# A graph layer on one core: the window table is read at the head of each group, TensorE branches before it waits, and the first edge block's matmuls come last

## The chip, the core and the metric

One NeuronCore of a Trainium2 chip runs the whole program. It has a matrix engine (TensorE, PE in the profile), a vector engine (VectorE, DVE), an activation engine (ScalarE, ACT), a general engine (GpSimd, POOL) and an engine that mostly issues DMAs (SyncE, SP). Each takes its own instructions in order, and they meet through semaphores. A name with a q behind it (DVEq, PEldq) is the engine's sequencer: register, branch, wait and DMA-issuing work, during which the engine itself may be idle or busy. The metric is device time in microseconds, lower is better.

## The reference

```
agg = jax.ops.segment_sum(x[src], dst, num_segments=50000)   # 25000 edges, sorted by dst
h = x + agg                                                  # 50000 x 512, float32
h = jax.nn.relu(h @ W1 + b1)                                 # W1, W2: 512 x 512
h = jax.nn.relu(h @ W2 + b2)
out = layernorm(x + h)                                       # along the 512 columns
```

`dst` is drawn as 50000 times the square of a uniform number, so the low nodes receive many edges and the high nodes few.

## The kernel before

The 50000 nodes are cut into 98 groups of 512 nodes (97 full ones and a rest). A group has two sides of 256 nodes (s = 0 and 1). The edges, sorted by destination, are read in windows of 128. Each side has at least one window, the base window. If its edges reach further, it has further windows: the first goes through a set of buffers called even, the next through a set called odd, and then even and odd take turns in a loop.

For one window SP loads the 128 index pairs (`side_*_rec`), POOL gathers 128 rows of x (`side_*_gath`), ACT rounds them to `side_*_hi`, and DVE makes a one-hot matrix (`side_*_local`, then `side_*_onehot`) and the remainder `side_*_lo`. PE then adds gathered rows times one-hot into `ps_hT`, four 128x256 matmuls for hi and four for lo. ACT seeds `ps_hT` with the transposed x of the group beforehand, and afterwards ACT and DVE drain it to `hT_hi` and `hT_lo`.

On PE a group g is: the first product (`ps_g` from `hT_*` and `w_*`, four quarters m = 0 to 3 of 12 matmuls), the aggregation `aggregate(0, g+1)` of side 0 of the next group, three tiles of the second product (12 matmuls each), `aggregate(1, g+1)` for side 1 behind the third tile, and the fourth tile. So an aggregation always runs one group ahead of the products that use it. DVE makes `hid_lo` for each quarter, places the base and the first further window of both sides between the quarters, and places the odd and later windows of side 0 behind the fourth quarter (`rest_further`), those of side 1 behind the residual of the third tile. ACT has the same pattern.

How many further windows a side has is not known when the program is built. DVE works out a table, `uses_row`, at the start; every engine then reads it while it runs, with a register load (`table`, L236), and branches on what it read. `first_further` (L249 to 253) reads two numbers, c0 and c1, and does the even window if c1 > c0. `rest_further` (L255 to 265) reads f0 and f1, does nothing unless f1 > f0, and reads two more numbers inside. All five engines call both, for both sides of every group.

In `aggregate` PE first waits for the base window and adds its hi half, then comes to the even window and to the odd loop with their own waits, and adds the lo half of the base window last, which signals that the side is complete (`agg_done`).

Of the kernel before, what the change touches and what calls it, by code (L numbers as in the profile page):

```python
# [8 lines left out]
I32 = mybir.dt.int32  # L9
ALU = mybir.AluOpType  # L10
# [3 lines left out]
P = 128  # L14
TILES = 4
UNITS = 2
# [55 lines left out]
def gnn_layer(nc, x, xT, edges, W1, b1, W2, b2, consts, edge_no, in_piece, out):  # L72
# [13 lines left out]
    with ctx:  # L86
        def sb(name, shape, dt=F32):
            return ctx.enter_context(nc.sbuf_tensor(name, shape, dt))
# [33 lines left out]
        uses_row = sb("uses_row", [1, 3 * UNITS * P], I32)  # L122

        w_hi = sb("w_hi", [P, 2, K, D], F32R)
        w_lo = sb("w_lo", [P, 2, K, D], F32R)
# [66 lines left out]
        hT_seeded = sem("hT_seeded")  # L192
# [45 lines left out]
        def even_uses(eng, s, g):  # L238
            return table(eng, 0, s, g), table(eng, 0, s, g + 1)

        def odd_uses(eng, s, g):
            return table(eng, 1, s, g), table(eng, 1, s, g + 1)

# [26 lines left out]
        def _(sp):  # L270
# [63 lines left out]
            def load_windows(g):  # L334
                for s in range(UNITS):
                    load_window(s, g)(sides[s].base, g, 0)
                if isinstance(g, int) and g == 0:
                    sp.wait_ge(table_ready, 2)
                for s in range(UNITS):
                    first_further(sp, s, g, load_window(s, g))  # L340
                for s in range(UNITS):
                    rest_further(sp, s, g, load_window(s, g))

            load_xT(0)
            sp.wait_ge(table_ready, 1)
# [16 lines left out]
        def _(pool):  # L362
# [56 lines left out]
                nc.gpsimd.tensor_scalar(shift[0:r, 0:n], t, -1.0, 0.0, ALU.mult, ALU.add).then_inc(norm_ready, 1)  # L419

            def gather_group(g, factors=True):
                for s in range(UNITS):
                    gather(sides[s].base, g)
                    first_further(pool, s, g, gather)
                if factors:
                    norm_factors(g - 2, FULL)
                for s in range(UNITS):
                    rest_further(pool, s, g, gather)

            gather_group(0, factors=False)  # L430
            gather_group(1, factors=False)
# [8 lines left out]
        def _(act):  # L440
# [68 lines left out]
            def first_windows(s, g):  # L509
                split_hi(sides[s].base, g)  # L510
                first_further(act, s, g, split_hi)

            def body(g, shape, then, after, first_group=False):
                hidden(g, shape, 0)
                if not first_group:
                    seed_g2(g, 2)
                if then:
                    first_windows(0, g + 1)
                hidden(g, shape, 1)
                if not first_group:  # L520
                    seed_g2(g, 0)
                if then:
                    first_windows(1, g + 1)
                hidden(g, shape, 2)
                hidden(g, shape, 3)
                if then:
                    rest_further(act, 0, g + 1, split_hi)
                    drain_hT(0, g + 1)
                    seed_hT(1, g + 1)
                if not first_group:  # L530
                    normalise(g - 1, FULL, (0, 1))
                if shape[1] == TILES:
                    seed_g2(g, 3)
                if not first_group:
                    normalise(g - 1, FULL, (2, 3))
                if then:
                    rest_further(act, 1, g + 1, split_hi)
# [9 lines left out]
                seed_g2(0, t)  # L547
            seed_hT(0, 0)
            act.wait_ge(table_ready, 2)
            first_windows(0, 0)  # L550
            first_windows(1, 0)
            rest_further(act, 0, 0, split_hi)
            drain_hT(0, 0)
            seed_hT(1, 0)
            rest_further(act, 1, 0, split_hi)
            drain_hT(1, 0)
            seed_hT(0, 1)
            for_groups(act, body)
# [6 lines left out]
        def _(dve):  # L565
# [69 lines left out]
            U = UNITS * P  # L635
# [7 lines left out]
            dve.wait_ge(turned, 1)  # L643
            nc.vector.tensor_copy(uses_col[:, :], ps_g2[0][:, 0:2 * UNITS]).then_inc(turned_read, 1)
            dve.wait_ge(rowed, 1)
            step(nc.vector.tensor_copy(uses_row[0:1, 0:2 * U], ps_g2[1][0:1, :]))
            nc.vector.tensor_tensor(uses_row[0:1, 2 * U:3 * U], uses_row[0:1, 0:U], uses_row[0:1, U:2 * U],
                                    ALU.subtract).then_inc(table_ready, 1)
# [20 lines left out]

                return work  # L670

            def first_windows(s, g):
                place(s, g)(sides[s].base, g)
                first_further(dve, s, g, place(s, g))

            def drain_hT(s, g):

# [39 lines left out]
                                                ALU.add).then_inc(norm_step, 1)  # L717

            def body(g, shape, then, after, first_group=False):
                hidden(g, shape, 0)  # L720
                if then:
                    first_windows(0, g + 1)
                hidden(g, shape, 1)
                if then:
                    first_windows(1, g + 1)
                hidden(g, shape, 2)
                hidden(g, shape, 3)
                if then:
                    rest_further(dve, 0, g + 1, place(0, g + 1))
                    drain_hT(0, g + 1)  # L730
                residual(g, shape, 0)
                statistics(g, shape, 0)
                residual(g, shape, 1)
                statistics(g, shape, 1)
                mean_and_variance(g, shape, 0)
                mean_and_variance(g, shape, 1)
                residual(g, shape, 2)
                if then:
                    rest_further(dve, 1, g + 1, place(1, g + 1))
# [8 lines left out]
            first_windows(0, 0)  # L748
            first_windows(1, 0)
            rest_further(dve, 0, 0, place(0, 0))  # L750
            drain_hT(0, 0)
            rest_further(dve, 1, 0, place(1, 0))
            drain_hT(1, 0)
            for_groups(dve, body)

# [2 lines left out]
        def _(pe):  # L758
# [43 lines left out]
            def further_window(w, use, window=0):  # L802
                pe.wait_ge(w.onehot_ready, use + 2)
                pe.wait_ge(w.lo_ready, use + 2)
                onto_hT(w.hi, w.onehot)
                onto_hT(w.lo, w.onehot).then_inc(w.agg_done, 1)
# [12 lines left out]
            def first_product(g, shape, m):  # L819
# [22 lines left out]
                last.then_inc(g2_done, 1)  # L842

            def body(g, shape, then, after, first_group=False):
                for m in range(K):
                    first_product(g, shape, m)
                if then:
                    aggregate(0, g + 1)
                second_product(g, shape, 0)
                second_product(g, shape, 1)  # L850
                second_product(g, shape, 2)
                if then:
                    aggregate(1, g + 1)
                second_product(g, shape, 3)

            aggregate(0, 0)
            aggregate(1, 0)
            for_groups(pe, body)


# [41 lines left out]
```

## Time and profile before

| | |
|---|---|
| median of 3 runs | 2647.22 us (2646.26 to 2647.89) |
| the profiled execution's own time | 2646.83 us |
| its span, first to last instruction | 2645.0 us |
| PE busy | 2525.4 us, 95% of the span |
| ACT, DVE, POOL busy | 1560.9, 1446.5, 573.7 us |
| mean granted clock of TensorE | 0.972 |

The profiled execution is 0.4 us faster than the median, and 1.8 us of its time lie outside its span. The granted clock of a stretch is the share of TensorE's full rate that it was given: 1.00 is 2.4 GHz and 0.50 is 1.2 GHz. "Busy" of PE is modelled with a pipelined tail, so neighbouring matmuls overlap in it; what counts is the distance between starts.

### The profile page before, as it was taken

What the parts mean: (1) busy time and instruction counts of PE and PEld (TensorE: products, weight loads), DVE (VectorE), ACT (ScalarE), POOL (GpSimd) and SP (SyncE); (2) the same over time, 40 slices, a digit from 0 to 9 for tenths busy, and PEclk for the clock granted to TensorE, in tenths of its full rate; (3) what the DMA queues carried; (4) which work ended last, traced back from release to release, by engine and by line L of the source; (5) the groups of instructions that cost most, each with busy time, mean ns of one, the idle gap of its engine ahead of it and who ended that gap; (6) DMA issues with size and microseconds to landing.
All of it is one profiled execution on the core that took longest, in us unless ns stands there. A gap on an engine that the chain in (4) does not pass through costs nothing.

```text
span 2645.0 us, 62600 instructions
## 1 busy us (share of the span) xinstructions
PE 2525.4 (95%) x11786; PEld 2085.6 (79%) x11787; DVE 1446.5 (55%) x2972; ACT 1560.9 (59%) x2649; POOL 573.7 (22%) x994
## 2 busy tenths in 40 slices
PE   4588889999999999999999999999999999999997
PEld 3576678888888888888888888888888888888886
DVE  4344455656556555555555555555555555555554
ACT  2234456666666666666666666666666666666664
POOL 3222122222222222221121121112112111211211
PEclk6788899999999999999999999999999999999999
DMA  4344335454545445344434434444443444344342
GB/s 126 95 131 134 123 135 186 132 186 135 183 134 176 160 147 178 129 153 167 144 137 167 158 132 154 167 144 138 163 161 133 150 167 150 134 160 167 132 146 74
DMA packets 187084, 389.06 MB, mean 147 GB/s; under 512 B 54392, under 2 KB 54392, under 8 KB 174496
## 3 DMA queue, kind: packets, MB, share of 16 engines
q1 hardware_dynamic: 111888, 209.23, 22.9%
q0 software_dynamic: 23600, 77.12, 10.3%
q10 hardware_dynamic: 51568, 102.41, 10.3%
q8 instruction: 8, 0.13, 0.0%
q14 instruction: 20, 0.16, 0.0%
HBM read 286.53 MB, written 102.86 MB: 147 GB/s over the span
## 4 chain that ended last, share of the span: by engine, by line
PE 93%; DMA 2%; DVEq 1%; issue 1%; DVE 1%; ACT 1%; SPq 0%; ACTq 0%; POOLq 0%; POOL 0%
PE ps_g L787 83%; PE ps_hT L787 10%; DMA side_odd_gath<-in_x,side_odd_rec 1%; DVEq L236 1%; DMA side_odd_rec<-by_dst 1%; DVE side_odd_lo L667 0%; ACT side_odd_hi L453 0%; DMA following<-in_edges 0%; ACTq L236 0%; PE ps_g L768 0%; SPq L236 0%; ACT ps_g L483 0%; SPq L330 0%; DVE side_odd_local L660 0%; PE ps_g L778 0%
## 5 line engine op out<-in xcount | busy, mean ns | idle before, releaser
L787 PE MATMUL ps_g<-w_hi,hid_hi 128*128 128x512 f32 x1564 | 625.1, 400 | 0.0
L787 PE MATMUL ps_g<-hT_hi,w_hi 128*128 128x512 f32 x1568 | 620.3, 396 | 1.4 <-DVE hT_lo L681 1.4
L787 PE MATMUL ps_g<-w_hi,hid_lo 128*128 128x512 f32 x1564 | 620.7, 397 | 0.0
L787 PE MATMUL ps_g<-hT_hi,w_lo 128*128 128x512 f32 x1568 | 620.7, 396 | 0.0
L787 PE MATMUL ps_g<-hT_lo,w_hi 128*128 128x512 f32 x1568 | 619.7, 395 | 0.0
L787 PE MATMUL ps_g<-w_lo,hid_hi 128*128 128x512 f32 x1564 | 618.6, 396 | 0.0
L482 ACT ACTIVATE hid_hi<-ps_g,b_col 128x512 fp32r<-128x512 f32 x392 | 269.4, 687 | 488.8 <-PE ps_g L787 488.7
L687 DVE TENSOR_TENSOR hid_lo<-ps_g,hid_hi 128x512 fp32r<-128x512 f32 x392 | 269.9, 689 | 443.4 <-ACT ps_g L483 443.4
L472 ACT CAST hT_hi<-ps_hT 128x512 fp32r<-128x512 f32 x392 | 210.6, 589 | 328.1 <-PE ps_hT L787 312.4
L697 DVE SCALAR_TENSOR_TENSOR rows<-ps_g,rows 128x512 f32 (+1 forms) x391 | 269.7, 690 | 233.7 <-PE ps_g L787 198.3
L681 DVE TENSOR_TENSOR hT_lo<-ps_hT,hT_hi 128x512 fp32r<-128x512 f32 x392 | 252.6, 686 | 261.0 <-ACT hT_hi L472 261.0
L413 POOL TENSOR_TENSOR inv_std<-var_eps,minus_half 128x4 f32<-128x4 f32 x98 | 102.0, 1040 | 1265.3 <-DVE var_eps L716 1265.3
L787 PEld LDWEIGHTS ps_g<-w_hi,hid_lo 128*128 128x128 f32 x1564 | 295.7, 189 | 74.1
L787 PEld LDWEIGHTS ps_g<-hT_hi,w_hi 128*128 128x128 f32 x1568 | 295.2, 188 | 72.7 <-DVE hT_lo L681 1.7
L787 PEld LDWEIGHTS ps_g<-hT_lo,w_hi 128*128 128x128 f32 x1568 | 295.3, 188 | 71.3
L787 PEld LDWEIGHTS ps_g<-hT_hi,w_lo 128*128 128x128 f32 x1568 | 295.1, 188 | 71.2
L787 PEld LDWEIGHTS ps_g<-w_lo,hid_hi 128*128 128x128 f32 x1564 | 296.9, 190 | 63.2
L787 PEld LDWEIGHTS ps_g<-w_hi,hid_hi 128*128 128x128 f32 x1564 | 296.9, 190 | 61.4
L395 POOL DMA_INDIRECT side_base_gath<-in_x,side_base_rec x196 | 211.5, 1079 | 468.5 <-issue 446.1
L463 ACT COPY ps_hT<-xT_in 128x512 f32 (+1 forms) x392 | 221.4, 591 | 141.6 <-DVE hT_lo L681 141.6
L498 ACT ACTIVATE rows<-rows,shift,inv_std (+1 forms) x391 | 296.2, 805 | 10.0 <-POOL shift L419 10.0
L704 DVE BATCH_NORM_STATS2 stats<-rows 128x6 f32 (+1 forms) x391 | 270.4, 692 | 42.9 <-DVE rows L697 4.3
(84 smaller groups left out, 2176.4 us busy)
## 6 DMA issues: line engine op xcount, KB each, us to landing
xT_in<-in_xT SPq DMA_DIRECT2D x98, 1024.0 KB, 7.3
rows<-in_x SPq DMA_DIRECT2D x97, 1024.0 KB, 5.4
out<-rows ACTq DMA_DIRECT2D x97, 1024.0 KB, 4.7
side_base_rec<-by_dst SPq DMA_DIRECT2D x196, 1.0 KB, 1.7
side_base_gath<-in_x,side_base_rec POOLq DMA_INDIRECT x196, 3.5
rows<-in_W SPq DMA_DIRECT2D x2, 1024.0 KB, 9.1
side_even_rec<-by_dst SPq DMA_DIRECT2D x77, 1.0 KB, 1.7
side_even_gath<-in_x,side_even_rec POOLq DMA_INDIRECT x77, 5.6
```

The lines of the kernel that those rows point to most:

```text
L236: return eng.value_load(uses_row[0:1, bass.ds(g + at, 1)], min_val=0, max_val=1 << 20)
L395: nc.gpsimd.indirect_dma_start(out=w.gath[:, :], out_offset=None, in_=x, in_offset=bass.IndirectOffsetOnAxis(ap=w.rec[:, 0:1], axis=0), bo ...
L413: link(1, nc.gpsimd.tensor_tensor(y, v, minus_half[0:r, 0:n], ALU.pow))
L463: nc.scalar.copy(ps_hT[i][:, :], xT_in[:, xT_slot(g, 2 * i, 2), s * UNIT:(s + 1) * UNIT]).then_inc(hT_seeded, 1)
L472: nc.scalar.copy(hT_hi[:, 2 * i:2 * i + 2, s * UNIT:(s + 1) * UNIT], ps_hT[i][:, :]).then_inc(hT_hi_ready, 1)
L482: nc.scalar.activation(hid_hi[:, m, 0:c], b[:, 0:c], ACT.Relu, bias=b1_col[:, m:m + 1])
L498: nc.scalar.activation(y, y, ACT.Identity, bias=shift[0:r, j:j + 1], scale=inv_std[0:r, j:j + 1]).then_inc(normed, 1)
L681: nc.vector.tensor_tensor(hT_lo[:, at[0], at[1]], ps_hT[i][:, :].rearrange("p (k n) -> p k n", k=2), hT_hi[:, at[0], at[1]].bitcast(F32), ...
L687: nc.vector.tensor_tensor(hid_lo[:, m, 0:c], ps_g1[BANK_OF[m]][:, 0:c], hid_hi[:, m, 0:c].bitcast(F32), ALU.subtract).then_inc(hid_lo_read ...
L697: nc.vector.scalar_tensor_tensor(y, ps_g2[BANK_OF[t]][0:r, :], 0.0, y, ALU.max, ALU.add).then_inc(g2_read, 1)
L704: nc.vector.bn_stats(stats[0:r, t, :], rows[0:r, slot(g, t), :]).then_inc(res_step, 1)
L787: return nc.tensor.matmul(out_, a, b, start=start, stop=stop, skip_group_check=True)
```

## The change

The table gets a fourth part: the number of further windows of each side, even plus odd uses, made by one more DVE operation at the start. At the head of each group every engine loads this number for both sides (`further_windows`, two loads), and `first_further` and `rest_further` branch on these registers. `first_further` then loads one number, inside its branch, in place of two before it. `rest_further` has the loads of f0 and f1 inside its branch. On PE `aggregate` does the even and odd windows first, if there are any, in one branch that stands ahead of the waits for the base window, and then both halves of the base window.

```
-        def first_further(eng, s, g, work):
-            c0, c1 = even_uses(eng, s, g)
-            with eng.If(c1 > c0):
-                work(sides[s].even, c0, 1)
-        def rest_further(eng, s, g, work):
-            f0, f1 = odd_uses(eng, s, g)
-            with eng.If(f1 > f0):
+        def further_windows(eng, g):
+            return [table(eng, 3, s, g) for s in range(UNITS)]
+        def first_further(eng, s, g, n, work):
+            with eng.If(n[s] > 0):
+                work(sides[s].even, table(eng, 0, s, g), 1)
+        def rest_further(eng, s, g, n, work):
+            with eng.If(n[s] > 1):
+                f0, f1 = odd_uses(eng, s, g)
                 lead = table(eng, 2, s, g) + 1
                 c1 = table(eng, 0, s, g + 1)
                 with eng.Fori(f0, f1) as f:
...
             dve.wait_ge(rowed, 1)
+            nc.vector.tensor_tensor(uses_row[0:1, 3 * U:4 * U], uses[0:1, 0:U], uses[0:1, U:2 * U], ALU.add)
...
-            def aggregate(s, g):
+            def aggregate(s, g, n):
...
+                with pe.If(n[s] > 0):
+                    pe.wait_ge(hT_seeded, (g * UNITS + s + 1) * 2)
+                    further_window(sides[s].even, table(pe, 0, s, g), 1)
+                    rest_further(pe, s, g, n, further_window)
                 w = sides[s].base
                 pe.wait_ge(hT_seeded, (g * UNITS + s + 1) * 2)
                 pe.wait_ge(w.onehot_ready, g + 2)
                 pe.wait_ge(w.lo_ready, g + 2)
                 onto_hT(w.hi, w.onehot)
-                first_further(pe, s, g, further_window)
-                rest_further(pe, s, g, further_window)
                 onto_hT(w.lo, w.onehot).then_inc(w.agg_done, 1)
...
             def body(g, shape, then, after, first_group=False):
+                if then:
+                    n = further_windows(pe, g + 1)
                 for m in range(K):
                     first_product(g, shape, m)
                 if then:
-                    aggregate(0, g + 1)
+                    aggregate(0, g + 1, n)
```

The bodies of DVE and ACT get the same two loads at their head; those of SP and POOL at the head of `load_windows` and `gather_group`.

On PE the beginning of an aggregation reads as follows in the order before; the matmuls are on L787, the loads on L236.

```order
L787 MATMUL ps_hT<-side_base_onehot,side_base_hi 128x256 x4
L236 TENSOR_LOAD uses_row
L236 ISA x2
L236 TENSOR_LOAD uses_row
L236 ISA x2
L252 COMPARE_AND_BRANCH
L803 REGISTER_ALU
L787 MATMUL ps_hT<-side_even_onehot,side_even_hi 128x256 x4
L787 MATMUL ps_hT<-side_even_onehot,side_even_lo 128x256 x4
L252 UNCONDITIONAL_BRANCH
```

In the order of the change the same engine and place begin with the branch (its matmuls are on L796, its branches on L819 and L257):

```order
L819 COMPARE_AND_BRANCH
L236 TENSOR_LOAD uses_row
L236 ISA x2
L814 REGISTER_ALU
L796 MATMUL ps_hT<-side_even_onehot,side_even_hi 128x256 x4
L796 MATMUL ps_hT<-side_even_onehot,side_even_lo 128x256 x4
L257 COMPARE_AND_BRANCH
```

The four base hi matmuls have left the head of the aggregation, and one load stands where two stood.

The end of an aggregation on PE, from the odd window on, in the order before:

```order
L787 MATMUL ps_hT<-side_odd_onehot,side_odd_hi 128x256 x4
L787 MATMUL ps_hT<-side_odd_onehot,side_odd_lo 128x256 x4
L263 ISA
L263 COMPARE_AND_BRANCH
L803 REGISTER_ALU
L787 MATMUL ps_hT<-side_even_onehot,side_even_hi 128x256 x4
L787 MATMUL ps_hT<-side_even_onehot,side_even_lo 128x256 x4
L263 UNCONDITIONAL_BRANCH
L261 REGISTER_ALU
L261 COMPARE_AND_BRANCH
L258 UNCONDITIONAL_BRANCH
L787 MATMUL ps_hT<-side_base_onehot,side_base_lo 128x256 x4
```

And in the order of the change, the last rows of the same piece:

```order
L796 MATMUL ps_hT<-side_even_onehot,side_even_lo 128x256 x4
L263 UNCONDITIONAL_BRANCH
L261 REGISTER_ALU
L261 COMPARE_AND_BRANCH
L257 UNCONDITIONAL_BRANCH
L796 MATMUL ps_hT<-side_base_onehot,side_base_hi 128x256 x4
L796 MATMUL ps_hT<-side_base_onehot,side_base_lo 128x256 x4
```

Behind the last further window there were four matmuls, now there are eight.

On DVE, between the last `hid_lo` of a group and the first operation of side 0's odd window, the order before has:

```order
L687 TENSOR_TENSOR hid_lo<-ps_g_0,hid_hi 128x512
L236 TENSOR_LOAD uses_row
L236 ISA x2
L236 TENSOR_LOAD uses_row
L236 ISA x2
L258 COMPARE_AND_BRANCH
L236 TENSOR_LOAD uses_row
L236 ISA x2
L236 TENSOR_LOAD uses_row
L236 ISA x2
```

The order of the change has there:

```order
L693 TENSOR_TENSOR hid_lo<-ps_g_0,hid_hi 128x512
L257 COMPARE_AND_BRANCH
L236 TENSOR_LOAD uses_row
L236 ISA x2
L236 TENSOR_LOAD uses_row
L236 ISA x2
L236 TENSOR_LOAD uses_row
L236 ISA x2
L236 TENSOR_LOAD uses_row
L236 ISA x2
```

The branch moved ahead of the loads; where it leads into the odd loop, four loads are executed in both orders.

## Rows read from the trace of the kernel before

**Rows 1.** The page: busy time, and the chain that ended last by engine.

```profile
PE 2525.4 (95%) x11786; PEld 2085.6 (79%) x11787; DVE 1446.5 (55%) x2972; ACT 1560.9 (59%) x2649; POOL 573.7 (22%) x994
...
PE 93%; DMA 2%; DVEq 1%; issue 1%; DVE 1%; ACT 1%; SPq 0%; ACTq 0%; POOLq 0%; POOL 0%
```

**Rows 2.** Stretches: length, busy PE, PEld, DVE, ACT, POOL, clock, DMA share, GB/s.

```profile
106.57:120.90 14.33, 12.93 (x60) 10.52 (x60) 7.67 (x18) 9.27 (x16) 3.80 (x4) 1.00 0.35 92
120.90:352.32 231.42, 184.53 (x841) 156.32 (x842) 103.77 (x229) 95.78 (x163) 54.79 (x75) 0.87 0.39 128
352.32:2636.00 2283.68, 2278.81 (x10688) 1877.04 (x10687) 1297.30 (x2629) 1430.83 (x2433) 484.57 (x878) 1.00 0.44 151
295.74:301.26 5.52, 5.52 (x19) 4.94 (x20) 1.29 (x2) 2.14 (x5) 2.78 (x3) 0.50 0.61 177
312.96:314.62 1.66, 1.66 (x13) 1.66 (x14) 0.00 (x0) 0.00 (x0) 0.00 (x0) 1.00 0.04 1
```

**Rows 3.** What PE waited for: us in total, times, longest.

```profile
PE ps_hT L787 <- DVE side_odd_lo L667: 77.8, 21, 7.0
```

**Rows 4.** PE in time, sides 0 and 1 of one group: start, length, operation, idle before.

```profile
289.89 0.63 PE L787 MATMUL ps_hT<-side_base_onehot,side_base_hi 128*128 128x256 f32 x4
...
295.74 1.19 PE L787 MATMUL ps_hT<-side_odd_onehot,side_odd_hi 128*128 128x256 f32 x4 [4.28 <-DVE side_odd_lo L667]
296.73 1.05 PE L787 MATMUL ps_hT<-side_odd_onehot,side_odd_lo 128*128 128x256 f32 x4
297.58 1.05 PE L787 MATMUL ps_hT<-side_base_onehot,side_base_lo 128*128 128x256 f32 x4
308.12 0.63 PE L787 MATMUL ps_hT<-side_base_onehot,side_base_hi 128*128 128x256 f32 x4
...
312.96 0.71 PE L787 MATMUL ps_hT<-side_odd_onehot,side_odd_hi 128*128 128x256 f32 x4 [3.26 <-DVE side_odd_lo L667]
```

**Rows 5.** DVE in time, before the odd windows of the same group.

```profile
291.36 0.69 DVE L687 TENSOR_TENSOR hid_lo<-ps_g,hid_hi 128x512 fp32r<-128x512 f32 x1 [0.27 <-ACT ps_g L483]
294.44 0.16 DVE L660 TENSOR_TENSOR side_odd_local<-side_odd_rec,const 128x1 f32<-128x1 int32 x1 [2.39 <-issue]
...
308.54 0.69 DVE L697 SCALAR_TENSOR_TENSOR rows<-ps_g,rows 128x512 f32 x1 [0.93 <-PE ps_g L787]
311.66 0.16 DVE L660 TENSOR_TENSOR side_odd_local<-side_odd_rec,const 128x1 f32<-128x1 int32 x1 [2.44 <-issue]
```

**Rows 6.** The chain that ended last: start, length, what; six aggregations' last runs.

```profile
74.31 4.64 PE ps_hT L787 x20
103.67 2.91 PE ps_hT L787 x12
...
231.58 1.76 PE ps_hT L787 x12
254.53 2.90 PE ps_hT L787 x12
...
350.65 1.67 PE ps_hT L787 x12
...
366.38 1.88 PE ps_hT L787 x16
```

**Rows 7.** The chain at the start: DVE making the table, SP reading it.

```profile
15.33 0.28 DVE further L638
...
20.69 0.42 DVE uses_row L647
21.13 0.27 SPq L236
...
29.59 0.20 SPq L330
```

**Rows 8.** Table loads of DVE: count, ns min/median/max.

```profile
L236 DVEq TENSOR_LOAD <-uses_row x812: 297/305/322, 29.8 to 2612.5; - x163
```

**Rows 9.** Around 1000 us, from PE's and DVE's timelines.

```profile
1005.42 0.39 PE L787 MATMUL ps_g<-hT_hi,w_hi 128*128 128x512 f32 x1
...
1003.48 1.29 DVE L681 TENSOR_TENSOR hT_lo<-ps_hT,hT_hi 128x512 fp32r<-128x512 f32 x2 [1.65 <-ACT hT_hi L472]
...
1009.69 0.69 DVE L687 TENSOR_TENSOR hid_lo<-ps_g,hid_hi 128x512 fp32r<-128x512 f32 x1 [1.79 <-ACT ps_g L483]
...
1012.92 0.69 DVE L667 TENSOR_TENSOR side_even_lo<-side_even_gath,side_even_hi 128x512 fp32r<-128x512 f32 x1
...
1016.66 0.63 PE L787 MATMUL ps_hT<-side_base_onehot,side_base_hi 128*128 128x256 f32 x4
```

**Rows 10.** PE's sequencer at the end of that loop pass.

```profile
L221 PEldq COMPARE_BRANCH  x1: 214/214/214, 1002.0 to 1002.0; - x1
```

More of the change, by code:

```diff
@@ L121, in gnn_layer @@
         uses_col = sb("uses_col", [P, 2 * UNITS])
-        uses_row = sb("uses_row", [1, 3 * UNITS * P], I32)
+        uses_row = sb("uses_row", [1, 4 * UNITS * P], I32)
         w_hi = sb("w_hi", [P, 2, K, D], F32R)
@@ L236, in table @@
             return eng.value_load(uses_row[0:1, bass.ds(g + at, 1)], min_val=0, max_val=1 << 20)
-        def even_uses(eng, s, g):
-            return table(eng, 0, s, g), table(eng, 0, s, g + 1)
         def odd_uses(eng, s, g):
@@ L338, in load_windows @@
                     sp.wait_ge(table_ready, 2)
+                n = further_windows(sp, g)
                 for s in range(UNITS):
-                    first_further(sp, s, g, load_window(s, g))
+                    first_further(sp, s, g, n, load_window(s, g))
                 for s in range(UNITS):
-                    rest_further(sp, s, g, load_window(s, g))
+                    rest_further(sp, s, g, n, load_window(s, g))
             load_xT(0)
@@ L421, in gather_group @@
             def gather_group(g, factors=True):
+                n = further_windows(pool, g)
                 for s in range(UNITS):
                     gather(sides[s].base, g)
-                    first_further(pool, s, g, gather)
+                    first_further(pool, s, g, n, gather)
                 if factors:
@@ L507, in store, with first_windows @@
                               rows[0:r, bass.ds((g % RING) * TILES, n), :]).then_inc(stored, 16)
-            def first_windows(s, g):
+            def first_windows(s, g, n):
                 split_hi(sides[s].base, g)
-                first_further(act, s, g, split_hi)
+                first_further(act, s, g, n, split_hi)
             def body(g, shape, then, after, first_group=False):
+                if then:
+                    n = further_windows(act, g + 1)
                 hidden(g, shape, 0)
@@ L517, in body @@
                 if then:
-                    first_windows(0, g + 1)
+                    first_windows(0, g + 1, n)
                 hidden(g, shape, 1)
@@ L522, in body @@
                 if then:
-                    first_windows(1, g + 1)
+                    first_windows(1, g + 1, n)
                 hidden(g, shape, 2)
@@ L526, in body @@
                 if then:
-                    rest_further(act, 0, g + 1, split_hi)
+                    rest_further(act, 0, g + 1, n, split_hi)
                     drain_hT(0, g + 1)
@@ L536, in body @@
                 if then:
-                    rest_further(act, 1, g + 1, split_hi)
+                    rest_further(act, 1, g + 1, n, split_hi)
                     drain_hT(1, g + 1)
@@ L549, in _ @@
             act.wait_ge(table_ready, 2)
-            first_windows(0, 0)
-            first_windows(1, 0)
-            rest_further(act, 0, 0, split_hi)
+            n = further_windows(act, 0)
+            first_windows(0, 0, n)
+            first_windows(1, 0, n)
+            rest_further(act, 0, 0, n, split_hi)
             drain_hT(0, 0)
             seed_hT(1, 0)
-            rest_further(act, 1, 0, split_hi)
+            rest_further(act, 1, 0, n, split_hi)
             drain_hT(1, 0)
@@ L670, in place, with first_windows @@
                 return work
-            def first_windows(s, g):
+            def first_windows(s, g, n):
                 place(s, g)(sides[s].base, g)
-                first_further(dve, s, g, place(s, g))
+                first_further(dve, s, g, n, place(s, g))
             def drain_hT(s, g):
@@ L719, in body @@
             def body(g, shape, then, after, first_group=False):
+                if then:
+                    n = further_windows(dve, g + 1)
                 hidden(g, shape, 0)
                 if then:
-                    first_windows(0, g + 1)
+                    first_windows(0, g + 1, n)
                 hidden(g, shape, 1)
                 if then:
-                    first_windows(1, g + 1)
+                    first_windows(1, g + 1, n)
                 hidden(g, shape, 2)
@@ L728, in body @@
                 if then:
-                    rest_further(dve, 0, g + 1, place(0, g + 1))
+                    rest_further(dve, 0, g + 1, n, place(0, g + 1))
                     drain_hT(0, g + 1)
@@ L738, in body @@
                 if then:
-                    rest_further(dve, 1, g + 1, place(1, g + 1))
+                    rest_further(dve, 1, g + 1, n, place(1, g + 1))
                     drain_hT(1, g + 1)
@@ L747, in _ @@
             dve.wait_ge(zeroed, 2 + 3 * UNITS)
-            first_windows(0, 0)
-            first_windows(1, 0)
-            rest_further(dve, 0, 0, place(0, 0))
+            n = further_windows(dve, 0)
+            first_windows(0, 0, n)
+            first_windows(1, 0, n)
+            rest_further(dve, 0, 0, n, place(0, 0))
             drain_hT(0, 0)
-            rest_further(dve, 1, 0, place(1, 0))
+            rest_further(dve, 1, 0, n, place(1, 0))
             drain_hT(1, 0)
@@ L800, in onto_hT, with further_window @@
                 return last
[L802 to L806, printed above, removed]
-            def aggregate(s, g):
+            def aggregate(s, g, n):
+                def further_window(w, use, window=0):
+                    pe.wait_ge(w.onehot_ready, use + 2)
+                    pe.wait_ge(w.lo_ready, use + 2)
+                    onto_hT(w.hi, w.onehot)
+                    onto_hT(w.lo, w.onehot).then_inc(w.agg_done, 1)
+                with pe.If(n[s] > 0):
+                    pe.wait_ge(hT_seeded, (g * UNITS + s + 1) * 2)
+                    further_window(sides[s].even, table(pe, 0, s, g), 1)
+                    rest_further(pe, s, g, n, further_window)
                 w = sides[s].base
@@ L844, in body @@
             def body(g, shape, then, after, first_group=False):
+                if then:
+                    n = further_windows(pe, g + 1)
                 for m in range(K):
@@ L852, in body @@
                 if then:
-                    aggregate(1, g + 1)
+                    aggregate(1, g + 1, n)
                 second_product(g, shape, 3)
-            aggregate(0, 0)
-            aggregate(1, 0)
+            n = further_windows(pe, 0)
+            aggregate(0, 0, n)
+            aggregate(1, 0, n)
             for_groups(pe, body)
```

2 lines of the change are left out of this document (1 added, 1 removed).

## The prediction

> **What bounds the kernel now.** I read the page first. PE is busy for 95% of the span and makes 93% of the chain that ended last [rows 1], so the question is where PE is not fed. The table of stretches answers it: from 352 us to 2636 us PE is busy in 2278.81 of 2283.68 us (a few matmul records are missing from the trace) at clock 1.00, and between 121 and 352 us it is busy in 184.53 of 231.42 us at a mean clock of 0.87 [rows 2]. Whatever the change does to loads and branches can then only count before 352 us, unless it makes PE wait in the long saturated part, where it has no wait to lose.
>
> PE's waits name the cause of the early loss: 77.8 us in 21 waits for `side_odd_lo`, the remainder of an odd window, made by DVE [rows 3]. Only low nodes have so many edges that a side needs an odd window. The chain shows the last of these aggregations at 350.65 us; the one at 366.38 has sixteen matmuls (base and even window) and no wait ahead [rows 6]. There are 14 aggregations that end behind such a wait, both sides of seven groups, and the chain passes through all 14.
>
> One group shows the mechanism. PE ends the first product, runs the base hi matmuls at 289.89 and the even window, then stands still for 4.28 us until `side_odd_lo` is there, runs the odd window at 295.74 and the base lo at 297.58 [rows 4]. DVE starts its last `hid_lo` at 291.36, 0.27 us after it fell idle, because it waits for ACT, which waits for PE's first product. Then the odd window's first operation starts at 294.44, with 2.39 us of "issue" before it: the four table loads [rows 5]. Side 1 is alike: base hi at 308.12, a residual that waits for PE's third tile at 308.54, four loads, the odd window's first operation at 311.66, PE's odd matmuls at 312.96 after 3.26 us idle [rows 4, 5]. So the time at which `side_odd_lo` comes is fixed by the end of PE's products plus a chain on ACT and DVE. It doesn't depend on the base hi matmuls, which run inside the shadow of that chain.
>
> **The change, part by part.**
>
> *The base hi matmuls move behind the wait.* The release stays where it is, so four matmuls leave a shadow that cost nothing and stand behind it, ahead of `agg_done` and of the next product. At the full clock sixteen such matmuls take 1.88 us [rows 6], 0.117 each, so four cost 0.47. At the half clock the pair 4.64 for twenty and 2.91 for twelve [rows 6] gives 0.216 each, 0.86 for four. Of the 14 aggregations eight run at half clock all through (2.90 to 2.91 for twelve matmuls, or 4.61 to 4.64 for twenty; three of the eight are in rows 6), the others wholly or partly at the full one (1.76 and 1.67 in rows 6). The sum is 8 x 0.86 + 6 x 0.47 = 9.7 us. The bounds are 14 x 0.47 = 6.6 and 14 x 0.86 = 12.0.
>
> *The clock.* PE will be idle 0.47 us longer before each of these, 4.75 us instead of 4.28 and 3.73 instead of 3.26. A wait of 4.28 us was followed by half clock from 295.74 to 301.26, and one of 3.26 us by 1.00 [rows 2, 4]. No row has a wait of 3.7 us in this state, so its price lies between nothing (as after 3.26) and what 5.5 us at half clock lose, 2.8 us (as after 4.28). Six of the 14 waits are of the shorter kind with full or part clock behind them: 0 to 16 us by the far end. 3.73 is nearer to 3.26 than to 4.28, and most of the six already had some half clock, so I take 1.5 us in all and keep up to 8 for the range.
>
> The Trainium skill, "TensorE: Matmul & The Clock Gate", section "HAM oscillation — how this bites in real kernels", tells of a kernel in which every wait for data puts TensorE back to half rate, and every return costs again. This trace agrees for the 4.28 us wait and not for the one of 3.26 us; read strictly it would put half rate behind all 14 waits, which is the third rival below.
>
> *Loads in the odd path.* This is the part that could pay. DVE's loads there are on the path; one load alone is 0.305 us and with its register work about 0.7 (2.39 idle and 0.69 of `hid_lo` over four) [rows 5, 8]. But the order shows four loads between the last `hid_lo` and the odd window in both kernels; the branch only comes first. Gain: 0, and at most a few hundredths from a branch that doesn't wait for a value just loaded. Both ends for this are 0 and -0.1 us for each of 14.
>
> *Loads in the even path and in sides with none.* One load less inside, two at the head of the group more. On DVE the last `hid_lo` waits for ACT (0.27 idle) [rows 5], so DVE being earlier there moves nothing. The two head loads, about 1.4 us, fall into DVE's wait for the first quarter, 1.79 us of idle at 1009.69 [rows 9]. Cost 0; without that cover DVE's next work would be 1.4 us late, and the even remainder, ready at 1013.61, has 3.05 us until PE takes that side at 1016.66 [rows 9]. That margin also covers the new order, in which PE waits for the even window ahead of the base one.
>
> *Head loads on PE.* At 1002.0 PE's sequencer was at the loop's end [rows 10], while the array came to the next first product at 1005.42 [rows 9]: 3.4 us ahead. Two loads of some 0.7 end near 1003.8, before `hT_lo`, for which that product waits anyway, is complete at 1004.77 [rows 9]. Cost 0, with 1 us to spare to that wait. The Trainium skill, "Advanced Engine Details and Errata", section "Engine Queue Depths", gives TensorE a queue of 64 against 8 for VectorE; by it the sum is the same, and the trace agrees as far as the 3.4 us go.
>
> *The start.* The added DVE operation on 1 x 256 numbers stands ahead of the table's release. Its like takes 0.28 (`further`) to 0.42 (`uses_row`) [rows 7]: +0.3 us. SP then executes eight loads from 21.13 to its first odd record's DMA at 29.59 [rows 7], and eight again in the new order (two, one, one, four): 0.
>
> The sum is 9.7 + 1.5 + 0.3 = 11.5 us on the profiled execution's 2646.8, which is 2658.3; the median of the runs is 0.4 above that execution, so 2658.7, rounded to 2658.5. The likeliest case itself reaches from 6.6 + 0.3 = 6.9 us more (2654) to 12.0 + 8 + 0.3 = 20.3 more (2667).
>
> **The rivals.** What this measurement can tell from no change is about 0.2%, 5.3 us.
>
> 1. *No change, 2649.* The waits shrink as the work moves, so that only the first groups pay. For it: DVE and ACT have less to load in the even path. Against it: the releasing chain starts at PE's own product end [rows 5] and has the same instructions. It needs at least half of 11.5 us to come back. 0.08.
>
> 2. *Faster, 2641.* If DVE, not ACT, were what holds the last `hid_lo`, the two loads saved in the even path would arrive at PE in each odd aggregation of side 0 and in part of side 1: 1.4 us times 12 is 17 us less, against 11.5 more, so 5.5 less. It decides where DVE's idle time before that `hid_lo` is nothing; it is 0.27 us [rows 5]. 0.06.
>
> 3. *Slower by the clock, 2668.* Half rate follows every one of the 14 waits. Then all moved matmuls cost 12.0 us and the shorter waits lose some more, 9 us in sum: 21 more. For it are the 4.28 us waits, against it the full clock after 3.26 us [rows 2, 4]. 0.08.
>
> 4. *Slower by PE's head loads, 2720 or more.* If the sequencer weren't ahead, up to 0.7 us in each of 97 groups would be seen in the saturated part: 68 us. Against it stand the 3.4 us of lead [rows 9, 10]. 0.02.
>
> The forecast has 0.76. **The numbers.** Faster by over 0.2% is rival 2 (0.06). Within 0.2% is rival 1 and a little of the forecast's low side (0.10). Slower is the rest (0.84). The range from 2651 to 2667 leaves out rivals 2 and 4, part of rival 1 and most of rival 3.
>
> **What the profile of the change would show.** PE's waits for `side_odd_lo` stay 21 or 22 but total about 77.8 + 14 x 0.47 = 84 us or more; a side 0 wait reads about 4.75 and a side 1 wait about 3.7. The last run of an aggregation has 16 matmuls (or 24) where it had 12 (or 20), 3.4 to 3.8 us at half clock. DVE's "issue" before the odd window stays near 2.4 us. The last odd aggregation ends near 363 instead of 352 us, and the length from there to the end is the same within 1 us. I would be wrong if DVE's issue gap shrank, if the saturated part changed its length, or if the half-rate stretches behind side 1's waits grew to the length of side 0's.

## The result, and the profile after

The changed kernel is slower. Its median is 2656.34 us (7 runs, 2655.15 to 2658.93) against 2647.55 us of the kernel before (7 runs, 2641.37 to 2651.94), a ratio of 1.0035 with a 95% interval of 1.0023 to 1.0047, or 6 to 12 us. The forecast was 2658.5 us with a range from 2651 to 2667. The profiled execution of the change is its longest run, 2658.93 us with a span of 2657.2.

PE's waits in the profile after, in total, times and longest, answer to [rows 3]:

```profile
PE ps_hT L796 <- DVE side_odd_lo L673: 86.0, 22, 7.0
PE ps_hT L773 <- DVE n_falls L590: 9.9, 1, 9.9
```

The waits for `side_odd_lo` grew by 8.2 us, of which one more counted wait is a part. The second line is PE's first wait of the run, for a count that DVE makes from the edge list. The profile before has for it:

```profile
PE ps_hT L764 <- DVE n_falls L585: 7.5, 1, 7.5
```

So 2.4 us of the difference between the two profiled spans were lost before anything that the change touches.

One group on PE in the profile after, start, length, operation and idle before, answers to [rows 4]:

```profile
296.89 0.64 PE L796 MATMUL ps_hT<-side_even_onehot,side_even_lo 128*128 128x256 f32 x4
302.36 1.19 PE L796 MATMUL ps_hT<-side_odd_onehot,side_odd_hi 128*128 128x256 f32 x4 [4.83 <-DVE side_odd_lo L673]
303.35 1.05 PE L796 MATMUL ps_hT<-side_odd_onehot,side_odd_lo 128*128 128x256 f32 x4
304.20 1.05 PE L796 MATMUL ps_hT<-side_base_onehot,side_base_hi 128*128 128x256 f32 x4
305.06 1.05 PE L796 MATMUL ps_hT<-side_base_onehot,side_base_lo 128*128 128x256 f32 x4
...
319.67 0.71 PE L796 MATMUL ps_hT<-side_odd_onehot,side_odd_hi 128*128 128x256 f32 x4 [3.82 <-DVE side_odd_lo L673]
```

The base hi matmuls now stand at 304.20, behind the wait. The waits are 4.83 and 3.82 us where they were 4.28 and 3.26. The four matmuls' 0.47 us make most of that, and there are some 0.1 us more.

DVE in the same group, ahead of the odd windows, answers to [rows 5]:

```profile
297.89 0.69 DVE L693 TENSOR_TENSOR hid_lo<-ps_g,hid_hi 128x512 fp32r<-128x512 f32 x1 [1.67 <-ACT ps_g L485]
301.06 0.16 DVE L666 TENSOR_TENSOR side_odd_local<-side_odd_rec,const 128x1 f32<-128x1 int32 x1 [2.48 <-issue]
...
318.38 0.16 DVE L666 TENSOR_TENSOR side_odd_local<-side_odd_rec,const 128x1 f32<-128x1 int32 x1 [2.54 <-issue]
```

The loads saved in the even path are real: DVE now idles 1.67 us instead of 0.27 before its last `hid_lo`. They bought nothing, since ACT still ends that wait. The issue time before the odd window, the only place on PE's path where a load counts here, went from 2.39 and 2.44 to 2.48 and 2.54 us. With the branch moved ahead of four unchanged loads that stretch is 0.1 us longer, not shorter.

The chain, start, length and what, answers to [rows 6]:

```profile
238.55 3.66 PE ps_hT L796 x16
262.03 3.40 PE ps_hT L796 x16
...
360.53 3.02 PE ps_hT L796 x16
```

Every run behind a wait is four matmuls longer, and the short ones of side 1 grew most, from 1.76 to 3.66 and from 1.67 to 3.02 us. That is more than four matmuls cost at any clock (0.86 us at half rate), so the old matmuls of these runs were slowed too. The stretches (length, busy times, clock) answer to [rows 2]:

```profile
302.36:306.82 4.46, 4.46 (x19) 4.27 (x20) 0.05 (x1) 0.67 (x2) 3.55 (x4) 0.50 0.54 127
363.55:2648.36 2284.81, 2279.77 (x10689) 1878.02 (x10687) 1296.17 (x2629) 1422.60 (x2433) 489.94 (x878) 1.00 0.44 151
319.67:322.77 3.10, 3.10 (x17) 3.10 (x18) 0.00 (x0) 0.00 (x0) 0.00 (x0) 0.63 0.21 66
```

The first line shows that half rate behind the wait of 4.83 us lasted until 306.82. From the last odd aggregation on, the profile after takes 2657.2 - 363.55 = 2293.7 us to its end and the profile before took 2645.0 - 352.32 = 2292.7. So of a difference of 12.2 us in span, 1 lies in the saturated part, 2.4 in the first wait, and the rest between, among the 14 waits. The 1 us isn't the head loads: by the same count e1 below, which has none of them, takes 2293.9 us, and e2, which has them all, 2292.6.

To tell idle time from half rate, take the stretch from the end of the second of the 14 aggregations to the end of the last, in which every kernel without added matmuls runs the same 901 recorded matmuls. First the profile before, then the profile after:

```profile
106.57:352.32 245.75, 197.45 (x901) 166.84 (x902) 111.44 (x246) 105.05 (x179) 58.59 (x79) 0.87 0.39 126
110.34:363.55 253.21, 198.51 (x901) 169.31 (x902) 111.31 (x246) 105.00 (x179) 60.50 (x78) 0.87 0.38 121
```

The stretch grew by 7.5 us. PE's idle time in it (length less busy) grew by 6.4, from 48.3 to 54.7, and its busy time by 1.1, which with the same matmuls is a slower clock.

### The profile page after: what moved, and what is told of

It reads as the page before. It is cut to its first block, busy times and chain, and to the rows that moved or that the text cites. A ratio compares the mean times of both kernels' runs of the same rounds, so it can differ in the third digit from the quotient of the medians.

```text
span 2657.2 us, 52762 instructions
## 1 busy us (share of the span) xinstructions
PE 2527.2 (95%) x11786; PEld 2089.4 (79%) x11787; DVE 1445.8 (54%) x2973; ACT 1552.7 (58%) x2649; POOL 580.8 (22%) x994
## 4 chain that ended last, share of the span: by engine, by line
PE 93%; DMA 2%; DVEq 1%; issue 1%; DVE 1%; ACT 1%; SPq 0%; ACTq 0%; POOLq 0%; POOL 0%
PE ps_g L796 83%; PE ps_hT L796 10%; DMA side_odd_gath<-in_x,side_odd_rec 1%; DVEq L236 1%; DMA side_odd_rec<-by_dst 1%; DVE side_odd_lo L673 0%; DMA following<-in_edges 0%; ACT side_odd_hi L455 0%; ACTq L236 0%; PE ps_g L777 0%; ACT ps_g L485 0%; SPq L236 0%; SPq L330 0%; DVE side_odd_local L666 0%; DVE side_odd_onehot L670 0%
## 5 line engine op out<-in xcount | busy, mean ns | idle before, releaser
L796 PE MATMUL ps_g<-hT_hi,w_hi 128*128 128x512 f32 x1568 | 621.0, 396 | 1.4 <-DVE hT_lo L687 1.4
L796 PE MATMUL ps_g<-w_hi,hid_hi 128*128 128x512 f32 x1564 | 622.2, 398 | 0.0
L796 PE MATMUL ps_g<-hT_hi,w_lo 128*128 128x512 f32 x1568 | 621.3, 396 | 0.0
L796 PE MATMUL ps_g<-hT_lo,w_hi 128*128 128x512 f32 x1568 | 620.4, 396 | 0.0
L796 PE MATMUL ps_g<-w_hi,hid_lo 128*128 128x512 f32 x1564 | 617.8, 395 | 0.0
L796 PE MATMUL ps_g<-w_lo,hid_hi 128*128 128x512 f32 x1564 | 616.2, 394 | 0.0
L796 PEld LDWEIGHTS ps_g<-hT_hi,w_hi 128*128 128x128 f32 x1568 | 295.6, 189 | 72.9 <-DVE hT_lo L687 1.7
L796 PEld LDWEIGHTS ps_g<-w_hi,hid_lo 128*128 128x128 f32 x1564 | 294.2, 188 | 73.7
L796 PEld LDWEIGHTS ps_g<-hT_lo,w_hi 128*128 128x128 f32 x1568 | 295.7, 189 | 71.4
L796 PEld LDWEIGHTS ps_g<-hT_hi,w_lo 128*128 128x128 f32 x1568 | 295.5, 188 | 71.4
L796 PEld LDWEIGHTS ps_g<-w_lo,hid_hi 128*128 128x128 f32 x1564 | 294.9, 189 | 62.3
L796 PEld LDWEIGHTS ps_g<-w_hi,hid_hi 128*128 128x128 f32 x1564 | 295.2, 189 | 60.9
L485 ACT ACTIVATE ps_g<-ps_g,b_col 128x512 f32<-128x512 f32 x392 | 255.6, 652 | 0.0
```

Source lines behind the costliest of these rows:

```text
L485: nc.scalar.activation(b[:, 0:c], b[:, 0:c], ACT.Relu, bias=b1_col[:, m:m + 1]).then_inc(hid_hi_ready, 1)
L796: return nc.tensor.matmul(out_, a, b, start=start, stop=stop, skip_group_check=True)
```

## The experiments

The theory was that four matmuls moved out of the shadow of a wait whose end they don't set. Its rivals were that the added head loads and the moved branches cost the time, and that the cost is mostly the clock's. Each kernel below was run 4 to 11 times beside the kernel before. The first four shared its runs (median 2646.36 us), as did the last four (2646.87 us). Differences below are between medians where nothing else is said; the ratios come from all runs, and where medians and means disagree the text says so.

### e1: the order alone

On TensorE, in the kernel before, with its old loads:

```
+                pe.wait_ge(hT_seeded, (g * UNITS + s + 1) * 2)
+                first_further(pe, s, g, further_window)
+                rest_further(pe, s, g, further_window)
                 w = sides[s].base
-                pe.wait_ge(hT_seeded, (g * UNITS + s + 1) * 2)
...
                 onto_hT(w.hi, w.onehot)
-                first_further(pe, s, g, further_window)
-                rest_further(pe, s, g, further_window)
                 onto_hT(w.lo, w.onehot).then_inc(w.agg_done, 1)
```

> The kernel before, with its table loads where they were, and only TensorE's order changed: even and odd windows first, the base window's eight matmuls last. Theory (four matmuls leave the shadow of the wait): the whole loss of the change is here, 7 to 12 us above before, and each aggregation that waits for an odd window ends in 16 or 24 matmuls; the waits for side_odd_lo total 84 us or more. Rival (the loads and the added operation cost): within 1 us of before.

Measured: 2655.64 us, ratio 1.0033 (1.0021 to 1.0044), 9.3 us above before. The waits in its profile:

```profile
PE ps_hT L787 <- DVE side_odd_lo L667: 83.4, 21, 7.0
```

That is 5.6 us more than in [rows 3], 0.40 for each of 14 waits. The 84 us expected were missed by 0.6. The loss of the whole change is there with none of its loads. The stretch of the last twelve aggregations reads:

```profile
107.81:360.52 252.71, 198.65 (x901) 169.19 (x902) 111.64 (x246) 105.02 (x179) 58.14 (x78) 0.87 0.38 122
```

Against before, PE's idle time grew by 5.8 us, 0.48 for each aggregation, which is four matmuls at the full-rate price, and its busy time by 1.2.

### e2: the loads and branches alone

The kernel of the change, with TensorE's old order:

```
                 onto_hT(w.hi, w.onehot)
+                with pe.If(n[s] > 0):
+                    further_window(sides[s].even, table(pe, 0, s, g), 1)
+                    rest_further(pe, s, g, n, further_window)
                 onto_hT(w.lo, w.onehot).then_inc(w.agg_done, 1)
```

> The change with TensorE's old order: base hi first, then the branches on the number loaded at the head, base lo last. Theory: within 1 us of before (0.3 us from the added operation at the start), waits for side_odd_lo near 77.8 us. Rival (loads at the head or the moved branches cost): 7 to 12 us above before, and a longer saturated part.

Measured: 2647.21 us, ratio 0.9995 (0.9986 to 1.0004). Neither the head loads nor the branches nor the added operation cost what this can resolve, which is 1 us at the upper end of the interval. Its DVE and PE show the small piece seen above:

```profile
294.07 0.23 DVE L666 TENSOR_TENSOR side_odd_local<-side_odd_rec,const 128x1 f32<-128x1 int32 x1 [2.47 <-issue]
```

```profile
295.43 0.72 PE L796 MATMUL ps_hT<-side_odd_onehot,side_odd_hi 128*128 128x256 f32 x4 [4.42 <-DVE side_odd_lo L673]
...
311.80 0.71 PE L796 MATMUL ps_hT<-side_odd_onehot,side_odd_hi 128*128 128x256 f32 x4 [3.36 <-DVE side_odd_lo L673]
```

Waits of 4.42 and 3.36 us against 4.28 and 3.26: about 0.1 us each, some 1.5 us over 14, at the edge of what the total can tell.

### e3: the opposite order

In the kernel of e2, seven of the base window's eight matmuls ahead of the further windows:

```
                 onto_hT(w.hi, w.onehot)
+                onto_hT(w.lo, w.onehot, range(K - 1))
                 with pe.If(n[s] > 0):
...
-                onto_hT(w.lo, w.onehot).then_inc(w.agg_done, 1)
+                onto_hT(w.lo, w.onehot, range(K - 1, K)).then_inc(w.agg_done, 1)
```

> As the loads-only kernel, but seven of the base window's eight matmuls run before the further windows and one, which signals, last. It is the same cause with the opposite sign: three matmuls less than in before stand behind each of 14 waits. Theory: 3 x 0.117 to 3 x 0.216 us for each, 5 to 9 us below before, so about 2640; waits for side_odd_lo shrink by about 0.35 us each, and 9 (or 17) matmuls stand at the end of such an aggregation. Rival (order is not the cause): no faster than the loads-only kernel.

Measured: 2637.5 us, ratio 0.9976 (0.9963 to 0.999), 8.9 us below before and 9.7 below e2, whose loads it has. Eight of its ten runs took 2636.0 to 2641.8 us, two took 2649.2 and 2650.4; by the means it is 6.2 us below before and 5.6 below e2. Why two runs were long isn't known. In PE's timeline the second side of one group reads:

```profile
301.04 0.63 PE L796 MATMUL ps_hT<-side_base_onehot,side_base_hi 128*128 128x256 f32 x4
301.51 0.52 PE L796 MATMUL ps_hT<-side_base_onehot,side_base_lo 128*128 128x256 f32 x3
...
305.98 0.71 PE L796 MATMUL ps_hT<-side_odd_onehot,side_odd_hi 128*128 128x256 f32 x4 [3.00 <-DVE side_odd_lo L673]
...
307.00 0.28 PE L796 MATMUL ps_hT<-side_base_onehot,side_base_lo 128*128 128x256 f32 x1
```

The wait shrank by 0.36 us against e2, three matmuls at 0.117. The theory holds in both directions; the loads rival predicted no gain here. By the medians the time fell by more than the matmuls alone are worth (14 x 0.35 = 4.9 us). The profiles show what else there is, e2 first, then e3:

```profile
106.62:353.91 247.29, 198.04 (x901) 167.17 (x902) 111.56 (x246) 105.04 (x179) 56.03 (x79) 0.87 0.39 125
105.51:344.50 238.99, 194.04 (x901) 163.26 (x902) 111.53 (x246) 105.10 (x179) 56.76 (x79) 0.89 0.40 129
```

Idle time fell by 4.3 us, the price of the matmuls, and busy time by 4.0 with a mean clock of 0.89 for 0.87.

### e4: the loads of side 1's odd path, executed early

In the kernel of e3, on VectorE; `odd_loads` executes the four loads for every group, needed or not:

```
                     drain_hT(0, g + 1)
+                    loaded = odd_loads(dve, 1, g + 1)
                 residual(g, shape, 0)
...
-                    rest_further(dve, 1, g + 1, n, place(1, g + 1))
+                    rest_further(dve, 1, g + 1, n, place(1, g + 1), loaded)
```

> As the seven-first kernel, and VectorE's four table loads for side 1's odd windows are executed for every group ahead of the residual of the first tile, where it idles, in place of between the residual of the third tile and the odd window. If those four loads are what side 1's wait consists of, the issue time before side_odd_local falls from 2.4 us to near nothing on side 1, the wait of 3.3 us to under 1.2, and the time falls by 7 x 2 to 7 x 2.8 us, plus less half rate: 15 to 25 us below the seven-first kernel, about 2620. If TensorE's own four loads or the gather come last there, less than 7 us. If the loads disturb the saturated part, it gets longer.

Measured: 2624.25 us (4 runs), ratio 0.9912 (0.9897 to 0.9926), 13.3 us below e3 and 15.6 by the means. It is at or below the low end of the 15 to 25 expected. Side 1 of one group, DVE first and then PE:

```profile
293.18 0.69 DVE L712 SCALAR_TENSOR_TENSOR rows<-ps_g,rows 128x512 f32 x1 [0.93 <-PE ps_g L806]
293.78 0.15 DVE L675 TENSOR_TENSOR side_odd_local<-side_odd_rec,const 128x1 f32<-128x1 int32 x1
```

```profile
295.56 0.71 PE L806 MATMUL ps_hT<-side_odd_onehot,side_odd_hi 128*128 128x256 f32 x4 [0.86 <-DVE side_odd_lo L682]
```

The issue time is gone and the wait fell from 3.00 to 0.86 us. But only six of the seven side 1 waits are in `body`; the first group's are in the prologue, which this kernel leaves as it was. Six times 2.14 is 12.8 us. The stretch agrees:

```profile
107.65:331.92 224.27, 192.01 (x901) 161.43 (x902) 111.16 (x246) 105.25 (x179) 58.26 (x79) 0.90 0.43 138
```

Against e3 it has 12.7 us less idle time and 2.0 less busy time.

### e5 and e6: the clock held up

Ten matmuls with a tile of zeros, which DVE makes once at the start, between the even window and the wait for the odd one, in the change (e5) and in the kernel of e2 (e6):

```
+                    if True:
+                        with pe.If(n[s] > 1):
+                            for _ in range(10):
+                                matmul(ps_hT[0][:, :], zeros_r[:, :], w_hi[:, 0, 0, :], False, True)
                     rest_further(pe, s, g, n, further_window)
```

> The change, and in each aggregation that needs an odd window TensorE runs ten 128x512 matmuls of a zero tile onto ps_hT (they add nothing) between the even window and the wait for the first odd one. They take 2.3 us of a wait of 3.7 to 4.8 us at full rate. If the half-rate stretches behind the waits come from the idle array, most of them vanish and the time falls by up to half of them, 15 to 25 us below the change. If the clock follows something else, the time stays within 2 us of the change or rises.

> The same ten filling matmuls in the loads-only kernel, which has TensorE's old order. With the clock held up in both, what is left between this and the filled change is the moved matmuls alone at full rate: 14 x 0.47 = 6.6 us, plus some more in the first two groups, which stay at half rate. If instead the cost of the change were mostly lengthened half-rate time, the two filled kernels would come out within 2 us of each other.

Measured: e5 2639.99 us, ratio 0.9974 (0.9962 to 0.9985), 16.4 us below the change's median. e6 2633.52 us, ratio 0.9952 (0.9938 to 0.9965), 13.7 us below e2. First e5's stretch with the odd aggregations, then e6's:

```profile
112.51:346.59 234.08, 206.72 (x1012) 171.42 (x1011) 110.08 (x244) 102.59 (x175) 55.15 (x76) 0.97 0.40 127
```

```profile
110.55:339.30 228.75, 207.03 (x1014) 171.50 (x1014) 110.06 (x244) 102.75 (x175) 55.24 (x76) 0.97 0.41 131
```

The mean clock of that stretch rose from 0.87 [rows 2] to 0.97 in both. By the ratios to the kernel before, the gains are 16 and 11 us. Matmuls of zeros, too, hold the granted clock up. A run of 16 matmuls behind a wait in e5's chain is 2.14 us in the place of 3.0 to 3.8:

```profile
344.45 2.14 PE ps_hT L798 x16
```

The clock isn't held everywhere: some of e5's runs of 16 behind a wait still take 3.08 and 3.41 us.

The two filled kernels differ by 6.5 us, 5.8 by the means, against the 6.6 expected for 56 matmuls at 0.117. With 7 and 5 runs that scatter by about 2 us, this difference is known to 2.5 us either way. The two stretches above say the same: PE is idle for 27.4 us of e5's and for 21.7 of e6's, 5.6 us less. Without filling, the order costs 9.3 us (e1). So some 6 us are the matmuls, and 2 to 3 us are half rate: 2.8 by the medians, a difference no larger than its own uncertainty, and about 2 by the profiles of e1 and before. There 1.2 us are busy time in the last twelve aggregations. The first two, at half rate in both profiles, take 1.7 us more (4.64 and 2.91 became 5.48 and 3.77), 0.8 above the full-rate price.

### e7 and e8: side 0 early too

In the kernel of e4, in the bodies of VectorE (shown) and ScalarE:

```
+                if then:
+                    rest_further(dve, 0, g + 1, n, place(0, g + 1))
                 hidden(g, shape, 3)
-                if then:
-                    rest_further(dve, 0, g + 1, n, place(0, g + 1))
```

And in e8 alone, on TensorE:

```
+                    if s == 0:
+                        with pe.If(n[s] > 1):
+                            for _ in range(6):
+                                matmul(ps_hT[0][:, :], zeros_r[:, :], w_hi[:, 0, 0, :], False, True)
```

> As the hoisted kernel, and ScalarE and VectorE do side 0's odd windows ahead of the fourth quarter's work instead of behind it, so that their table loads start before TensorE ends its first product. If the four loads behind that point are what side 0 waits for, side 0's waits fall from 4.05 to about 2.5 us and the time by 7 to 12 us below the hoisted kernel, about 2614. If another chain (gather, TensorE's own loads) comes last, less than 3 us.

> As the side-0-early kernel with six filling matmuls of zeros in side 0's waits only. If some half rate is left behind side 0's waits there, 2 to 8 us less than the side-0-early kernel; if those waits have become too short to lower the clock, no gain, and up to 1.4 us for each wait that the filling overruns.

Measured: e7 2604.33 us, ratio 0.9837 (0.9824 to 0.985), 19.9 us below e4, more than the 7 to 12 expected. e8 2601.56 us, ratio 0.9834 (0.982 to 0.9847): no difference from e7 that can be told. Side 0 of one group in e7, DVE and then PE:

```profile
260.91 0.16 DVE L676 TENSOR_TENSOR side_odd_local<-side_odd_rec,const 128x1 f32<-128x1 int32 x1 [1.73 <-issue]
...
262.50 0.69 DVE L703 TENSOR_TENSOR hid_lo<-ps_g,hid_hi 128x512 fp32r<-128x512 f32 x1 [0.45 <-ACT ps_g L494]
```

```profile
262.20 0.71 PE L808 MATMUL ps_hT<-side_odd_onehot,side_odd_hi 128*128 128x256 f32 x4 [1.57 <-DVE side_odd_lo L683]
```

The odd window is placed before the last `hid_lo`, and the wait is 1.57 us. It was 4.05 in e3's and e4's timelines at such a place. The expectation counted the loads only down to 2.5 us, and left out that the chain through ACT and the last `hid_lo` goes too, and much of the half rate with it. The stretch of the last twelve aggregations, and the saturated part:

```profile
105.15:306.53 201.38, 181.61 (x901) 152.26 (x902) 110.81 (x246) 104.73 (x179) 57.65 (x79) 0.96 0.48 154
306.53:2588.67 2282.14, 2279.95 (x10688) 1877.67 (x10687) 1287.39 (x2629) 1431.75 (x2433) 487.29 (x872) 1.00 0.44 151
```

Against e4 the idle time is 12.5 us less, and the busy time 10.4 less with a mean clock of 0.96 for 0.90, without any filling. From 306.53 to the end of the span at 2600.3 are 2293.8 us, as long as in e1 (2293.9), so the unconditional loads don't disturb the saturated part. This version beats the kernel before by 1.6% and, by the medians, the change by 2.0%.

## Why the prediction was right, step by step

**The bound.** PE fills the time from the last odd aggregation on, 2293 to 2294 us in the two kernels compared. Right: everything was decided before.

**The moved matmuls** were put at 9.7 us, with bounds of 6.6 and 12.0. The mechanism was right: the release stayed and four matmuls went behind it. At the full-rate price they are 6.6 us, and that is what PE's idle time shows (e1, and e5 against e6). The 3.1 us on top, for eight aggregations at half rate, were mis-sized. They took a half-rate stretch as if it grew with the work inside it. In one group PE worked for 5.52 us of it before [rows 2] and for 4.46 us after, with four more matmuls behind the wait. In the chains, the last runs of the second to the fourteenth aggregation grew from 38.2 to 51.0 us together, while the twelve products between them shrank from 141.6 to 136.3. Of the 12.8 us that the runs gained, 6.1 are 52 matmuls at full rate, and of the other 6.7 us the products gave back 5.3.

**The clock** was put at 1.5 us more, so half rate came to 4.6 us in all; measured were 2 to 3. The reasoning was weaker than the number. It let the length of a wait decide on the clock behind it, but the kernel before has both clocks behind both lengths:

```profile
271.88 1.20 PE L787 MATMUL ps_hT<-side_odd_onehot,side_odd_hi 128*128 128x256 f32 x4 [3.28 <-DVE side_odd_lo L667]
334.37 0.71 PE L787 MATMUL ps_hT<-side_odd_onehot,side_odd_hi 128*128 128x256 f32 x4 [4.28 <-DVE side_odd_lo L667]
```

The first four matmuls are at half rate behind 3.28 us and, in the second line, at full rate behind 4.28 us. So one of the six waits "of the shorter kind" was a long one. And 3.8 us didn't go as 3.26: in the profile before, two of the 14 runs behind a wait are at full rate all through (1.66 and 1.67 us for twelve matmuls). In the profile after none is; sixteen take 3.02 us at the least, where 1.88 is full rate.

**The sum.** 11.5 us were forecast, 8.8 measured between the medians. Half rate, 4.6 where 2 to 3 came, makes up most of the excess. That the last odd aggregation ended near 363 us as forecast is partly luck, as 2 of its 11 us come from the longer wait at the start.

**The loads in the odd path** were put at 0, and at best at a small gain. They lost about 0.1 us for each wait. The forecast had room only for a gain; the sign of this small term was wrong, and in the total it can't be seen (e2).

**The even path, the head loads and the start** were put at 0, 0 and 0.3 us. e2, which has all three, is within 0.1% of before. DVE's idle time before its last `hid_lo` grew by 1.4 us without effect, as the cover said.

**The rivals.** No change and faster both needed the releasing chain to become earlier, and it became 0.1 us later. The condition of the clock rival, half rate behind every one of the 14 waits, holds in the profile after, and with it came much of the last sign named for being wrong: side 1's last four runs of sixteen take 3.66 to 3.02 us, where side 0's take 3.40 to 3.76. The rival's price did not come: it put 9 us on the waits beside 5.4 on the half-rate matmuls, and half rate cost 2 to 3 in all. Twelve of the 14 waits had half rate behind them already. Of PE's head loads nothing was seen in the saturated part, 2292.6 us in e2 and 2292.7 before.

On half rate in general: in the profile after, half rate follows every one of the 14 waits, of 3 to 7 us; behind e7's wait of 1.57 us there was none (0.71 us for four matmuls). The Trainium skill, "TensorE: Matmul & The Clock Gate", section "HAM oscillation — how this bites in real kernels", tells of a kernel in which every wait for data puts TensorE back to half rate. The trace after agrees; in e7 it doesn't hold for so short a wait.

What stays open is where the 0.1 us in DVE's issue time comes from, and how the loss divides between matmuls and half rate to better than 1 or 2 us. The difference between one branch between two pairs of loads and one branch ahead of four wasn't tried by itself.

## What to carry to other kernels

Work that an engine does while it waits for another is free only as long as it stands ahead of the wait; before reordering inside such a place, find out what releases the wait and whether the moved work has any part in it. Count loads and branches on the path that releases the bound engine, and not in total: here most of the saved loads were in places with slack, and the four that mattered stayed, until they were moved for 13 us and more. Here matmuls added inside half-rate stretches cost about their full-rate price; whether a longer wait makes more such stretches is a question of its own.

## What the runs showed of the hardware

Ten 128x512 matmuls of zeros, put into a wait that the array would idle through, brought the mean clock of the stretch from 0.87 to 0.97 and, by the medians, 14 to 16 us (11 to 16 by the ratios), with no other edit but the tile of zeros. I had not expected a kernel whose loss looked like waiting for DVE to owe so much to the clock.

The same wait doesn't always meet the same clock. At one place the odd matmuls behind 4.28 us idle ran at half rate from the start [rows 4]; in e2 at the same group, behind 4.42 us idle, the first four were still at full rate (0.72 us for four, against 1.19). Within the kernel before, waits of 3.28 and 4.28 us show it the other way about. A single profiled execution can't be asked for the price of one such wait.
